# Row maxima that run 15 units ahead of the scores, and no longer 16, in an attention kernel

### Which function is being tuned?

```python
x = x + 0.5 * _L0_ffn_ref(_layernorm(x), Wg, w1, w2)
x = x + _L0_attn_ref(_layernorm(x), wq_w, wq_b, wk_w, wk_b, wv_w, wv_b)
x = x + 0.5 * _L0_ffn_ref(_layernorm(x), Wg, w1, w2)
# _L0_attn_ref:
xq = _apply_rope((x @ wq_w.T + wq_b)...)   # xk likewise, xv without rope
scores = jnp.einsum('bhqd,bhkd->bhqk', q, k) / np.sqrt(HD)
attn = jax.nn.softmax(scores.astype(jnp.float32), axis=-1)
out = jnp.einsum('bhqk,bhkd->bhqd', attn, v)
```

### What does the change do?

The lead of the maxima over the scores becomes a number of units, LEAD = 15, where it was two quads, 16 units. The last maximum of quad q + 1 is now computed beside unit 0 of quad q. The shift is turned beside unit 4 of the quad before, where it was unit 3, and the third and fourth projection and the turned tokens each move a unit later, to units 21 and 13 of a batch. The opening has 15 units with maxima alone.

```diff
--- before.py
+++ after.py
@@ -76,9 +76,10 @@
 PAIR_COLS = 2 * (HEAD_DIM + 1)
 PREPARED, PREPARED_LATER = 6, 4
 
-SHIFT_AT = 3
-USES_AT = {"turn": 5, "project0": 6, "project2": 20, "v": 31,
-           "sums of before": 2, "sums": 24, "tokens": 12, "logits": 17, "counts": 23}
+LEAD = 15
+SHIFT_AT = 4
+USES_AT = {"turn": 5, "project0": 6, "project2": 21, "v": 31,
+           "sums of before": 2, "sums": 24, "tokens": 13, "logits": 17, "counts": 23}
 STEPS_AT = {"measure first": 0, "measure second": 0, "aggregate": 0, "invert before": 2, "invert": 25,
             "top": 17, "below": 17, "first": 20, "place": 22, "loc": 25}
 
@@ -953,14 +954,18 @@
 
 
 
+        def ahead(q, j):
+
+            return divmod(q * UNITS + j + LEAD, UNITS)
+
         def ring_order():
 
-            order = [("max", q, j) for q in range(2) for j in range(UNITS)]
+            order = [("max", *divmod(u, UNITS)) for u in range(LEAD)]
             for q in range(ALL_QUADS):
                 for j in range(UNITS):
                     order.append(("scores", q, j))
-                    if q + 2 < ALL_QUADS:
-                        order.append(("max", q + 2, j))
+                    if ahead(q, j)[0] < ALL_QUADS:
+                        order.append(("max", *ahead(q, j)))
             return order
 
         RING_ORDER = ring_order()
@@ -1584,8 +1589,8 @@
                 q = b * QUADS + g
                 for j in range(UNITS):
                     score_pair(pe, q, j)
-                    if q + 2 < ALL_QUADS:
-                        max_pair(pe, q + 2, j)
+                    if ahead(q, j)[0] < ALL_QUADS:
+                        max_pair(pe, *ahead(q, j))
                     if (g, j) in uses:
                         kind, n = uses[g, j][:2]
                         if kind == "shift":
@@ -1641,8 +1646,8 @@
                 q = b * QUADS + g
                 for j in range(UNITS):
                     at = g * UNITS + j
-                    if q + 2 < ALL_QUADS:
-                        take_max(dve, q + 2, j)
+                    if ahead(q, j)[0] < ALL_QUADS:
+                        take_max(dve, *ahead(q, j))
                     if b > 0 and at == STEPS_AT["invert before"]:
                         invert_sums(dve, 2 * b - 1)
                     if at == STEPS_AT["invert"]:
@@ -1938,9 +1943,8 @@
             prep_measure_half(dve, 1, 1)
             prep_aggregate(dve, 1)
             prep_normalize(dve, nc.vector, 1)
-            for q in range(2):
-                for j in range(UNITS):
-                    take_max(dve, q, j)
+            for u in range(LEAD):
+                take_max(dve, *divmod(u, UNITS))
             attend_all(dve, dve_batch)
             divide_last(dve, ALL_PAIRS - 1)
             add_late_residual(dve, BATCH - 1)
@@ -2021,18 +2025,18 @@
             pe.wait_ge(prep_kept, kept_before(1))
             pe.wait_ge(sides_rotated, 4)
             prep_turn(pe, 1)
-            for q in range(2):
-                for j in range(UNITS):
-                    max_pair(pe, q, j)
-                    if (q, j) in ((0, 2), (0, 3), (0, 4), (0, 5)):
-                        project(pe, 1, j - 2)
-                    if (q, j) == (0, 6):
-                        project_v(pe, 1)
-                    if (q, j) == (1, 1):
-                        turn_shift(pe, 0)
-                        pe.wait_ge(prep_kept, kept_before(2))
-                    if q == 1 and j > 0:
-                        keep_array_busy(pe, 4, 1)
+            for u in range(LEAD):
+                q, j = divmod(u, UNITS)
+                max_pair(pe, q, j)
+                if (q, j) in ((0, 2), (0, 3), (0, 4), (0, 5)):
+                    project(pe, 1, j - 2)
+                if (q, j) == (0, 6):
+                    project_v(pe, 1)
+                if (q, j) == (1, 1):
+                    turn_shift(pe, 0)
+                    pe.wait_ge(prep_kept, kept_before(2))
+                if q == 1 and j > 0:
+                    keep_array_busy(pe, 4, 1)
             attend_all(pe, pe_batch)
 
             for half in range(2):
```

### Where does the old version spend its time?

The page is one execution under the profiler, slowest core; times in us unless marked ns, Lnnn a source line. Parts: engine busy times, 40 slices in busy tenths (PEclk is TensorE's granted clock), DMA queues, the critical chain, the costliest instruction groups (busy, mean ns, idle before and its releaser), DMA issues.

```text
span 622.8 us, 13279 instructions
## 1 busy us (share of the span) xinstructions
PE 570.7 (92%) x4973; PEld 305.9 (49%) x4973; DVE 442.0 (71%) x949; ACT 365.2 (59%) x503; POOL 396.3 (64%) x630
## 2 busy tenths in 40 slices
PE   4879898989799999999999999999999998999991
PEld 4859787956222333333333333333333332889991
DVE  5745454166969888988988988988999970246651
ACT  2104343012268888887888887887887888045550
POOL 1148886237956687789789888867742615227773
PEclk9679899989879999999999999999999999999997
DMA  8744553224311152152152152142151100134430
GB/s 255 267 143 133 172 161 103 77 93 127 120 53 61 57 167 74 58 165 90 57 172 89 54 171 88 53 142 84 53 166 51 46 19 13 32 87 136 142 93 23
DMA packets 59026, 64.60 MB, mean 104 GB/s; under 512 B 8438, under 2 KB 41999, under 8 KB 58962
## 3 DMA queue, kind: packets, MB, share of 16 engines
q1 hardware_dynamic: 49897, 47.82, 24.9%
q0 software_dynamic: 4096, 8.18, 4.5%
q10 hardware_dynamic: 4969, 7.75, 3.7%
HBM read 37.04 MB, written 23.66 MB: 97 GB/s over the span
## 4 chain that ended last, share of the span: by engine, by line
PE 64%; ACT 4%; POOL 4%; DVE 4%; issue 3%; DMA 2%; SPq 1%; POOLq 0%; DVEq 0%
PE psum L1478 20%; PE psum L1455 11%; PE psum L1387 9%; PE psum L838 5%; PE psum L818 5%; PE psum L343 5%; PE psum L1251 3%; ACT probs L1464 3%; DVE neg_max L1399 3%; POOL prep_xn L1209 2%; PE psum L651 1%; PE psum L1267 1%; DMA q_ring<-shift_t 1%; PE psum L1493 1%; ACT out_t L1487 1%
## 5 line engine op out<-in xcount | busy, mean ns | idle before, releaser
L1399 DVE TENSOR_REDUCE neg_max<-psum 128x2 f32<-128x1024 f32 x256 | 304.7, 1221 | 41.9 <-PE psum L1387 38.6
L1464 ACT ACTIVATE probs<-psum 128x1024 f32<-128x1024 f32 x256 | 260.9, 1024 | 61.4 <-PE psum L1455 51.6
L1478 PE MATMUL psum<-probs,v_ring 128*32 128x256 f32 x2048 | 164.9, 394 | 1.8 <-ACT probs L1464 1.8
L1455 PE MATMUL psum<-q_ring,k_ring 51*128 51x512 bf16 x512 | 100.7, 390 | 4.5 <-DVE neg_max L1399 2.1
L1387 PE MATMUL psum<-k_ring,q_ring 48*128 48x512 bf16 x512 | 99.9, 388 | 3.5 <-ACT probs L1464 1.2
L1455 PEld LDWEIGHTS psum<-q_ring,k_ring 51*128 51x128 bf16 x512 | 24.5, 92 | 112.0 <-issue 62.8
L1478 PEld LDWEIGHTS psum<-probs,v_ring 128*32 128x32 f32 x2048 | 40.5, 108 | 66.1 <-issue 49.6
L838 PE MATMUL psum<-w_sb,hidden 128*128 128x128 f32 x512 | 67.4, 277 | 0.0
L838 PEld LDWEIGHTS psum<-w_sb,hidden 128*128 128x128 f32 x512 | 64.8, 194 | 1.6
L818 PE MATMUL psum<-slot_xn_t,w_ring 128*128 128x256 f32 x256 | 61.8, 385 | 0.9 <-ACT slot_xn_t L846 0.9
L850 ACT ACTIVATE hidden<-psum 128x512 f32<-128x512 f32 x64 | 38.0, 596 | 41.3 <-PE psum L818 41.2
(11 more groups left out here) (182 smaller groups left out, 615.1 us busy)
## 6 DMA issues: line engine op xcount, KB each, us to landing
w_ring<-w SPq DMA_DIRECT2D x32, 256.0 KB, 2.6
q_ring<-qk_rows SPq DMA_DIRECT2D x64, 96.0 KB
k_ring<-qk_rows SPq DMA_DIRECT2D x62, 96.0 KB
qk_rows<-parts SPq DMA_DIRECT2D x15, 384.0 KB, 3.5
qk_rows<-parts SPq DMA_DIRECT2D x15, 256.0 KB, 3.6
proj<-proj SPq DMA_DIRECT2D x48, 64.0 KB, 1.9
slots<-stage ACTq DMA_DIRECT2D x1, 2336.0 KB, 11.1
slot_rows<-slots SPq DMA_DIRECT2D x16, 146.0 KB
```

Of the source, the lines that this page charges most:

```text
L1399: nc.vector.tensor_reduce(neg_max[:, q % 2, :, j], psum[:, bank:bank + 2, :], AX.X, ALU.max, negate=True).then_inc(max_used, 1)
L1455: i = nc.tensor.matmul(psum[:, ring_bank(("scores", q, j)) + par, :], k_ring[rows, g, pair, tile * P:(tile + 1) * P], q_ring[rows, g, pair ...
L1464: nc.scalar.activation(probs[:, tile, 2 * pair:2 * pair + 2, :], psum[:, bank:bank + 2, :], ACT.Exp, scale=SCALE).then_inc(scores_used, 1)
L1478: i = nc.tensor.matmul(psum[32 * head:32 * head + 32, BENCH["weighed", pair], columns], v_ring[:, q % QUADS, tile, head, :], probs[:, tile ...
```

### What were the times without the change?

| | before |
|---|---|
| median of 3 runs | 626.75 us |
| the profiled execution's own time | 624.72 us |
| its span | 622.8 us |
| TensorE matmul busy | 570.7 us (92%) |
| VectorE busy | 442.0 us (71%) |
| ScalarE busy | 365.2 us (59%) |
| GpSimd busy | 396.3 us (64%) |
| TensorE between 220 and 260 us | 39.48 of 40 us |
| VectorE between 220 and 260 us | 35.68 of 40 us |
| ScalarE between 220 and 260 us | 33.26 of 40 us |

### What did the forecast say?

TensorE was taken to set the pace. Later shift loads add 8.0 us (6.0, about 1.0 and about 1.0), less 1.1 and some 2: about 5 us slower, so 631.5 us, between 626.5 and 636.0.

### Faster or slower?

The kernel now needs 1.1% more time.

The changed kernel took 634.13 us (median of 26 runs, 625.61 to 642.02) against 626.12 us for the kernel before (26 runs, 618.6 to 631.53). The ratio is 1.0109, with a 95% interval of 1.0078 to 1.0139. The ratio counts only runs within 1.5% of the fastest of their kernel, while the medians hold all of them; it comes to about 6.8 us.

The account below looks back on a forecast made before the run.

Parts of the forecast that it names:

- The likeliest class, within 1%: Whole kernel: a time within 1% of the kernel before, chance 0.65; slower by over 1% had 0.30, faster 0.05.
- TensorE sets the pace, so a wait of it is lost: Attention stage: TensorE is busy 98% of it, and a longer wait for the shift is not made up.
- The shorter opening and the longer end are worth 1.1 us: Opening and end: units of about 1.2 and 1.1 us go, one joint unit of 1.25 us comes; 1.1 us less.
- Ordinary quads can take a later turn: Ordinary quads: a shift turned 1.2 us later fits, as its load's issue ends 3.97 us before the first scores.
- The queue's run passes the unit on to the next shift load, five times 1.2 us: First quads of five batches: the back-to-back SP queue ends a unit later while scores wait; 6.0 us more.
- 1.0 us at the boundary near 192 us: Boundary near 192 us: the later shift adds about 1.0 us.
- 1.0 us for the short last quads and the tokens' bank: Last two batches' short quads (2.9 us of room) and the bank the tokens' turn finds fresh: about 1.0 us more.
- Some 2 us given back as VectorE catches up: Attention stage: VectorE's catching up gives back some 2 us of the added time.

### Why the prediction came out as it did

The forecast was 631.5 us, 4.8 us above the kernel before, in a range of 626.5 to 636.0; measured were 634.13 us and a ratio of 1.0109. The direction, the main mechanism and the range held. The likeliest class, within 1%, was narrowly missed. That the number came so near is partly luck: several terms of the sum missed, in both directions, and one cost was not in it.

**The main cause.** Attention goes in batches of four quads, a quad in 8 units of about 1.2 us. The shift is the set of negated row maxima that a quad's scores need as rows of q_ring. Turning it a unit later leaves less time until those scores, 4.83 us and no longer 5.95 where nothing waits, and in the second quad of a batch the load cannot start at once. It stands at the end of a run of the SP queue without a gap (the shift of the quad before, parts, partners, tokens, a quad's rows), so that the queue came to it only 1.9 to 3.1 us after the turn in batches 1 to 4. With one exchange in that queue, the parts written ahead of the shift's load, this was 1.0 us, the changed kernel took 623.83 us, a ratio of 1.0007 (0.9950 to 1.0065) against 1.0109 (1.0078 to 1.0139) without it, and the score matmuls' waits for the shift fell from 4.9 us in 5 places to none (for their weight loads, from 8.6 to 1.2 us). With the exchange in both kernels the change adds 1.14 us from quad 1's to quad 31's first scores; without it, 7.93 us.

**TensorE sets the pace, so a wait of it is lost: right.** The matmuls' waits for the shift's load grew from 2.0 us in 2 places to 4.9 us in 5 between the two profiles, and the stretch from the first maximum to the last scores by 6.13 us. VectorE and ScalarE did what they did before and idled more.

**The shorter opening and the longer end are worth 1.1 us: right in kind, a little less in size.** The first scores come 0.82 us sooner after the first maximum (17.26 against 18.08 us), and the two last quads take 0.14 us more. In the same opening quad 0 took 0.99 us less after (15.45 against 16.44), but in the other six kernels it took 14.7 to 15.3 us with either lead, so that is no gift of the change. Without this chance difference the stretch would have grown by about 7.1 us.

**Ordinary quads can take a later turn: right.** The quad whose load ended 3.97 us ahead of its scores still had 2.86 us in the profile after, and neither waited: 11.27 us from first scores to first scores before, 11.26 after.

**The queue's run passes the unit on to the next shift load, five times 1.2 us: mechanism right, term too large.** It rested on 5.8 us of waits in 6 places, five of them at such runs; but that view lists the wait of a matmul and of its weight load apart, and there were 4 places. Between the second and the third quads of those five batches the kernel took 56.66 us for 53.59, 3.07 us more, and 0.61 us more in a sixth batch, which I hadn't counted. Only two of them took about the full 1.2 us (1.21 and 1.14). In one of the others the run has no load of tokens: there the queue was free at 427.44 us, ahead of the shift's load at 427.68, and the cost was 0.14 us. Two others were held up in the kernel before already, by a load of tokens that took 1.3 to 1.4 us of issue and not 0.6. In the sixth batch the queue was free too: the queue came to the load 1.0 us after the turn, and the scores could start only 2.70 us after the end of its issue, where 2.27 us were enough with the parts written first. So that part is the load's landing and not the queue's hold. The Trainium skill, DMA: Bandwidth & Descriptors, in the section on the anatomy of one DMA, says that semaphore waits happen on the issuing sequencer and that the DMA engines only work off their queues. By that, whatever stands behind a wait is held up with it. The traces agree twice: with the parts moved out from behind the wait the loss went, and with the shift's load moved ahead of a quad's loads these were held up behind it in turn, the maximum matmuls waited 24.3 us for them in 7 places, and the kernel took 672.32 us.

**1.0 us at the boundary near 192 us, and 1.0 us for the short last quads and the tokens' bank: these terms missed.** The first boundary took 9.77 us after and 9.86 before, although a wait of 0.41 us appeared. The last five stretches from quad to quad took 51.71 us together for 51.49: even a load whose issue ended 1.78 us ahead of the scores cost nothing there (10.17 us for the quad before them in both; the DMA engines were 18% busy). With tokens and late projection moved alone, and the shift left, the kernel took 625.72 us (ratio 1.0025, 0.9970 to 1.0081), and its waits for the shift were 1.3 us.

**Some 2 us given back as VectorE catches up: missed, nothing came back.** The quad behind the wait of 1.06 us took 12.23 us, and so it did with the parts written first, where nothing had waited; behind the wait of 1.04 us it took 12.23 against 12.24, and behind that of 1.00 us 12.68 against 12.23. Leaving out one fall of the clock (next point), the stretch from quad 1's to quad 31's first scores grew by 7.93 - 2.77 = 5.16 us, more than the 2.9 us by which the matmuls' waits grew.

**What the sum lacked: the clock.** After TensorE's weight loads had waited 1.93 us for the shift at 287.49 us, its granted clock fell to 0.50 (1.2 GHz) and came back by 298 us. That quad took 14.89 us, against 12.12 in the kernel before, 2.77 us more, and 12.23 with the parts written first. This is over a third of the 7.93 us. In the kernel before, whose longest wait of this kind was 1.53 us, no row showed a fall after the opening. Without the fall and without quad 0's chance difference the growth is 6.13 - 2.77 + 0.99 = 4.35 us, against the 4.8 forecast; the terms that were too large and the 2 us that did not come back nearly cancelled. The Trainium skill, TensorE: Matmul & The Clock Gate, under why this matters for your kernels, warns of idle gaps between bursts of matmuls, after which the clock is back at its lower level, but of longer gaps than this one. In the trace the clock fell behind a gap of 1.45 us between matmuls, and the measurement decides. That the wait made it fall is read from the order of events in the traces; no run tested it apart.

**Lead or placement.** With the lead at 15 units and the shift turned beside unit 3 the kernel took 626.28 us (ratio 1.0038, 0.9989 to 1.0087), and from quad 1's to quad 31's first scores it took 336.56 us, where it was 336.24 before and 344.17 after. With the lead at 16 and the shift beside unit 4 it took 640.6 us (1.0177, 1.0041 to 1.0313) with waits for the shift in 7 places. The loss goes with the turn and not with the lead.

Open is how often the clock falls from execution to execution; one profile was seen per kernel. The changed kernel's runs spread over 16.4 us, and those with the parts written first over 9.2 us, which would fit falls that come in some runs and not in others, but this was not shown. Open too is where the 1.14 us go that the change adds even with the exchange.

### What carries over to other kernels?

Ask of a step that is moved later not only whether its own consumer has the room, but what stands behind it on the same in-order queue: here every ordinary quad had room for it, and the loss came through the next load of the same kind, one quad on. Put work whose inputs are ready ahead of an item that waits, and check first that nothing urgent gets behind a wait in return. A wait of TensorE in a matmul-bound stretch can cost more than itself through the clock: in one trace a wait of 1.45 us was followed by a fall that made the quad 2.77 us longer. When a view lists waits, see whether weight load and matmul are listed apart for one and the same wait.

### What did the runs show of the hardware that was not expected?

The clock fell after a gap of 1.45 us between matmuls in the changed kernel, but not after gaps of 1.06, 1.04 and 1.00 us in the same run. With lead 16 and the later turn it fell after gaps of 1.90 and 1.24 us and not after one of 1.65 us, so the length of the gap alone does not decide it.

Issuing the same loads does not always take the same time: the four partner loads took 2.42 to 3.88 us, and the load of tokens 0.42 to 1.65 us. In a run of the queue without gaps such a delay is passed on: where the load of tokens took 1.31 us in the kernel before, the shift load behind it began 2.70 us after the turn, and 1.96 us where it took 0.58 us.
